# Routed experts: where the first expert's rows are gathered

## The edit

The wait for the table of row numbers and the five gathers of expert 0 leave GpSimd's program in the routing stage. The gathers become GpSimd's first instructions in the expert stage, inside `unless`, ahead of the memset of `y`. GpSimd's wait for the stored rows stays in the routing stage.

```diff
 # route_last
         @block.gpsimd
         def _(pool):
             for par in range(2):
                 pool.wait_ge(router.xn_stored[par], 16 * TILES // 2)
-            pool.wait_ge(rows_ready, 1)
-            routing.gather(pool, xn_rows, 0)
...
 # routed_experts, GpSimd
+                routing.gather(pool, xn_rows, 0)
                 pool.memset(y[:, ST - 1, :], 0.0).then_inc(y_ready, 1)
                 for e in range(EXPERTS):
                     if e + 1 < EXPERTS:
```

## What the kernel has to compute

```python
x = x + xattn0(layernorm(x), ctx, ...)
x = x + ffn0(layernorm(x), w_gate, w_up, w_down)
x = x + long_conv(layernorm(x), k, fside, ctx, ctx, 8)
x = x + experts(layernorm(x))

def experts(x):                       # x: 8 x 256 x 512, EXPERTS 8, TOP_K 2, MLP 1024
    top_k_weights, top_k_indices = jax.lax.top_k(x @ gate_kernel, 2)
    combine = sum over k of softmax(top_k_weights) * one_hot(top_k_indices, 8)
    inter = jax.nn.silu(x @ w0_kernel[e]) * (x @ w1_kernel[e])      # for every e
    return sum over e of combine[e] * (inter @ wo_kernel[e])
```

## Where the time went without the edit

| what | value |
|---|---|
| median of three runs | 2120.47 us (2117.94 to 2123.2) |
| profiled execution: its own time | 2119.25 us |
| profiled execution: span | 2117.5 us |
| PE (TensorE matmul) busy | 1925.9 us, 91% of the span |
| DVE (VectorE) busy | 1084.5 us, 51% |
| ACT (ScalarE) busy | 773.7 us, 37% |
| POOL (GpSimd) busy | 444.8 us, 21% |

### Its profile

How to read it: one execution, slowest core, us unless ns; L and a number is a source line. 1 busy time by engine, 2 the same in 40 slices (tenths; PEclk the granted TensorE clock), 3 DMA queues, 4 the chain that set the end, 5 groups by cost and what they waited for, 6 DMA issues and landing times. The chain is left out here.

```text
span 2117.5 us, 28038 instructions
## 1 busy us (share of the span) xinstructions
PE 1925.9 (91%) x10181; PEld 1442.2 (68%) x10182; DVE 1084.5 (51%) x1634; ACT 773.7 (37%) x1332; POOL 444.8 (21%) x381
## 2 busy tenths in 40 slices
PE   3788898899699999999989999994999999999996
PEld 2333343333478888888877888784789998898875
DVE  5777887785432323223336555655443444444342
ACT  2366776678321212112113333331433333332331
POOL 3112222200000000000006777771020220220111
PEclk7799999999789999999998999997999999999998
DMA  7343333330110100100117889983351433442431
GB/s 196 67 88 67 65 72 65 58 57 2 60 60 0 60 0 0 59 0 0 40 44 194 241 234 239 241 228 101 117 139 68 121 85 124 134 133 78 118 95 21
DMA packets 90738, 199.49 MB, mean 94 GB/s; under 512 B 16648, under 2 KB 26984, under 8 KB 90632
## 3 DMA queue, kind: packets, MB, share of 16 engines
q1 hardware_dynamic: 80088, 176.88, 30.1%
q0 software_dynamic: 8960, 18.89, 4.8%
q10 hardware_dynamic: 1584, 2.36, 0.6%
HBM read 151.14 MB, written 23.33 MB: 82 GB/s over the span
## 5 line engine op out<-in xcount | busy, mean ns | idle before, releaser
L456 DVE TENSOR_REDUCE a_maxima<-a_ring 128x2 f32<-128x1024 f32 x256 | 304.1, 1219 | 55.6 <-PE a_ring L604 55.6
L369 ACT ACTIVATE a_weights<-a_score_ps 128x512 f32<-128x512 f32 x468 | 254.2, 595 | 135.7 <-PE a_score_ps L632 130.3
L1645 PE MATMUL c_y<-c_toeplitz,c_kv_hi 128*128 128x512 f32 (+2 forms) x768 | 215.1, 361 | 0.7 <-ACT c_v_t L1441 0.7
L986 DVE TENSOR_TENSOR f_inter<-f_silu,f_gu_ps 128x512 f32<-128x512 f32 x64 | 44.0, 687 | 319.9 <-ACT f_silu L902 319.9
L2086 DVE TENSOR_TENSOR e_inter<-e_silu,e_unit 128x320 f32<-128x320 f32 (+1 forms) x88 | 50.8, 578 | 262.4 <-PE e_unit L2149 241.4
L902 ACT ACTIVATE f_silu<-f_gu_ps 128x512 f32<-128x512 f32 x64 | 38.3, 598 | 378.1 <-PE f_gu_ps L1028 378.1
L2009 POOL DMA_INDIRECT out<-e_y,r_add_rows x40 | 64.7, 1617 | 503.1 <-DVE e_y L2103 494.3
L2149 PE MATMUL e_unit<-e_x_hi,e_gu_hi 128*128 (+1 forms) x704 | 158.7, 347 | 8.1 <-issue 7.1
L1645 PEld LDWEIGHTS c_y<-c_toeplitz,c_kv_hi 128*128 128x128 f32 x768 | 136.4, 191 | 34.6 <-DVE c_prod L1555 11.7
L2149 PE MATMUL e_unit<-e_x_lo,e_gu_hi 128*128 (+1 forms) x704 | 158.4, 347 | 0.0
L2149 PE MATMUL e_unit<-e_x_hi,e_gu_lo 128*128 (+1 forms) x704 | 158.3, 347 | 0.0
(11 more groups left out here) (273 smaller groups left out, 3574.6 us busy)
## 6 DMA issues: line engine op xcount, KB each, us to landing
r_raw<-in_experts SPq DMA_DIRECT2D x64, 768.0 KB, 4.4
r_raw<-in_ctx_heads SPq DMA_DIRECT2D x128, 256.0 KB, 5.6
c_toeplitz<-k_split SPq DMA_DIRECT2D x32, 512.0 KB, 7.8
f_raw<-in_ffn SPq DMA_DIRECT2D x16, 768.0 KB, 6.6
a_ctx_raw<-in_ctx SPq DMA_DIRECT2D x8, 512.0 KB, 3.6
a_stack0q<-a_qk_hi SPq DMA_DIRECT2D x64, 64.0 KB, 2.3
a_stack1k<-a_qk_hi SPq DMA_DIRECT2D x64, 64.0 KB, 2.3
a_stack1q<-a_qk_hi SPq DMA_DIRECT2D x64, 64.0 KB, 2.3
```

What stands on the lines that cost most here:

```text
L369: act.activation(weights[:, step % 2, 2 * u + half, :], score_ps[:, (2 * pair + half) % BANKS, :], ACT.Exp, scale=SCALE).then_inc(exp_done, 1)
L456: dve.tensor_reduce(maxima[:, h // 8, :, h % 8 // 2, tc], unit_banks(("max", m, i)), AX.X, ALU.max).then_inc(taken, 1)
L986: dve.tensor_tensor(inter[:, par, :], silu[:, par, :], gu_ps[:, bank(g, t, m), 1, :], ALU.mult).then_inc(mult_done, 1)
L1645: pe.matmul(y[:, mc * P:T], products[:, h % 2, mc, cols], toeplitz[:, slot, part, 0:T - mc * P], start=(mc == k == 0), stop=False)
```

## Timing with the edit

The edit hardly moved the run time (-0.21%).

The changed kernel took 2118.42 us (median of 20 runs, 2111.64 to 2126.26) against 2122.68 us for the kernel before (20 runs, 2117.94 to 2126.91): 4.3 us less. The ratio is 0.9979, with a 95% interval of 0.997 to 0.9989; times 2122.68 that is 2.3 to 6.4 us less. The profiled execution took 2114.98 us.

A forecast was written before the change was run, and what follows sets the result against it. No throughput bound at the change: TensorE idles 16.7 us on a handover held by GpSimd's drain. Release 7.8 us earlier, less the gathers' later start, gives 6 to 7 us; 5.9 taken off gives 2114.6 us, range 2110.5 to 2118.5.

The forecast's parts named there:

- the mechanism at the release: Handover from routing to expert stage: without gathers under GpSimd's drain, VectorE arrives last and the release comes 7.8 us earlier.
- the gathers' later start: Start of expert stage: gathers start 1.0 us after the release, at 1473.8 instead of 1470.6, the last near 1479.3.
- The landing: Expert 0's gathers: the last one's rows are there 3.4 to 4.8 us after its start, at 1482.7 to 1484.1.
- 6 to 7 had been forecast: End of the expert stage's first 20 transposes: near 1484 to 1485 instead of 1491.2, 6 to 7 us gained.
- this stretching: Start of expert stage: VectorE and ScalarE splitting the first weights may stretch the gathers' issue, so 5.9 us was taken.
- everything behind the transposes shifts whole: Work after the first transposes: shifted whole by the gain, 5.9 us, since TensorE leads there, busy 91%.
- The way to a loss: Expert stage: gathers wait for VectorE's splits, start 2.08 us apart, land in 7.1 us; 3.7 us later, 2124.2 us; slower 0.03.

## Looking back

### Why the prediction held, and where its sum was off

The forecast was 2114.6 us, 5.9 us less than before, with a range of 2110.5 to 2118.5 us; measured were 2118.42 us, 4.3 us less, at the upper edge of that range. Part of that closeness to the edge is the baseline and not the change: the forecast counted from 2120.47 us, the median of three runs, and the median of 20 runs was 2122.68; 4.3 us less than 2120.47 is 2116.2. The direction was right, and so was the mechanism at the release; the size was too large. In the profiles 3.1 us were gained up to the expert's first down product (its first gate and up products lie between the transposes and it) instead of 5.9: 2.0 us of the difference are one term that was left out, the clock, and 0.8 us the gathers' later start.

**The main cause: a stage's end no longer waits for gathers in flight.** All engines are released into the expert stage only when each has drained, and GpSimd's drain lasted until its gathers had landed: 8.27 us with five gathers, 3.9 us with a single one left in the routing stage, 0.05 us with none. When GpSimd waited for the landing itself ahead of the drain, the drain shrank to 0.47 us and the release stayed within 0.7 us of where it had been. Counted from the end of VectorE's last routing instruction, the release moved from 8.2 to 0.4 us, 7.8 us earlier. That step, 7.8 us forecast at the release, was exact.

**The gathers' later start: right in kind, 1.5 us too small.** The last was forecast to start 6.9 us after VectorE's last routing instruction and started 8.4 us after it (1479.91 - 1471.54). They were forecast to start 1.0 us after the release, which is what a memset of GpSimd had needed, and to spread over 5.5 us. In the trace the first starts at 1473.69 us, 1.7 us after the release, 0.85 us of it after the test that opens the expert stage was through (1472.84 us), and they spread over 6.2 us: the second and third took 1.44 and 1.42 us, where before the change they took 1.15 and 0.95, while VectorE split the first weights. The landing, 4.2 us for the last gather, lay in the forecast's 3.4 to 4.8. The 20 transposes of the first expert's tiles therefore ended 5.1 us earlier (1485.23 against 1491.19 us, less the 0.87 us by which this execution's routing stage ended sooner), where 6 to 7 had been forecast; of that, 0.1 to 1.1 us had been taken off for this stretching. With the gathers left out and plain DMAs of the first 640 rows issued earlier in their place, the first gate product, TensorE's first work behind the transposes, came 2.2 us sooner after the routing stage's end than in the changed kernel: this is the wait that the gathers' later start costs.

The Trainium skill, SBUF — State Buffer, section "SBUF: two separate sides", says that a VectorE operation with two SBUF inputs and a GpSimd operation that reads SBUF exclude each other from a shared port pair for a whole instruction. The 1.44 and 1.42 us fall on VectorE's splits, which subtract one SBUF tile from another, while the gathers take their row numbers from an SBUF tile, and agree in direction; that this port is the cause no run here shows.

**What failed: that everything behind the transposes shifts whole.** This was taken from TensorE's busy share of 91%, and the sum had no term for TensorE's clock. The first gate product moved 5.1 us earlier, the first down product only 3.1: the same products took 12.95 us instead of 10.98, because the first twelve ran wholly or partly at a granted clock of 0.50, that is 1.2 GHz. With small products put into TensorE's waits the clock was up in time and the same stretch took 11.0 us, with the next weights landing as before; so it was the clock and not the DMA traffic. Behind the first down product the executions before and after ran alike: 614.3 and 614.1 us to the end. So 7.8 us at the release less 2.7 until the first gate product less 2.0 for the clock leave 3.1 us, inside the measured 2.3 to 6.4.

**The way to a loss did not occur.** A loss of 3.7 us had been considered; it needed GpSimd to wait until VectorE's splits were over, near 1478.4 us, and every gather to start 2.08 us after the last; the first three were issued during the splits, at most 1.74 us apart.

**What stays open.** Why the clock was up in time before the change, and whether it is late in every execution of the changed kernel, as each kernel has one profile. In the two executions where the release came 8 to 9 us after the routing stage's end (the kernel before, and the one in which GpSimd waited for the landing) the products up to the first down product took 11.0 us; in the three with an early release and nothing put into the waits they took 13.0, 13.1 and 13.8 us. TensorE's idle time ahead of the first transpose differed as well, 16.7 and 17.5 us against 9.1 to 10.6 us, and no run varied it by itself. With gathers left out, the transposes ran as closely as before, over 5.6 us, and yet the clock stayed at 1.2 GHz for another 5.9 us of products. So the gaps between transposes alone do not settle when it rises.

### What to carry to other kernels

Before the end of a stage that all engines leave together, look at each engine's drain: here indirect DMAs issued by GpSimd as its last act held everybody until they had landed, although their rows in the timeline end earlier. Moving them behind the release gains the time up to the engine that arrives next (7.8 us here) less what their consumer then waits for, and the consumer's wait should be counted from GpSimd's own start in the new stage. Before and after, TensorE began the transposes at the lower clock; what differed was whether it had risen by the first long products. Price these at both levels.

### What the runs showed of the hardware

The granted clock rose at very different points after the idle handover, as 1 us stretches show (start:end and length, TensorE's busy us and instructions, granted clock, DMA share, GB/s). Before, after 16.7 us without TensorE work, it rose in the last microsecond of the transposes, 4.4 us or more after their start at 1485.81 us:

```profile
1489.20:1490.20 1.00, 1.00 (x5) 0.50 0.81 320
1490.20:1491.20 1.00, 0.96 (x5) 0.77 0.28 117
```

With the gathers replaced by plain DMAs, after 9.1 us without TensorE work, it rose over 12 us after their start at 1480.65 us, with 5.6 us of transposes, a pause of 1.0 us and then products without a break in between:

```profile
1491.30:1492.30 1.00, 1.00 (x4) 0.50 0.62 205
1492.30:1493.30 1.00, 1.00 (x4) 0.54 0.83 221
1493.30:1494.30 1.00, 1.00 (x6) 1.00 0.61 221
```

And TensorE took 5.2 to 5.5 us from the release to its first instruction of the expert stage, with or without gathers (1480.6 to 1485.81 us before, 1475.2 to 1480.65 us without), where ScalarE took 0.9 us (1480.6 to 1481.54 us before).
